# The order of the bands: the short top band third in place of first

## Chip, cores and metric

The kernel runs on all 8 cores of one Trainium2 chip. Each core takes two of the sixteen images; the weights are the same everywhere and the cores exchange nothing. The metric is device time in microseconds of the slowest core. Engines are called TensorE (PE, its weight loads PEld), VectorE (DVE), ScalarE (ACT), GpSimd (POOL) and SyncE (SP, which issues the DMAs).

## The reference

Two residual blocks follow each other on x of shape (16, 128, 56, 56), each on a group-normalised x:

```python
x = x + _L0_conv_ref(_gn(x), ...)   # grouped 3x3 conv k, per-pixel 3x3 kernels w applied to v, channel attention
x = x + _L1_conv_ref(_gn(x), ...)   # deformable 3x3 convolution, group norm, ReLU
```

The second block is where the change lies. A 3x3 convolution gives two offsets for each of 9 taps and each pixel. Each tap samples the image bilinearly at the displaced place (four corners, zero outside), and the 9 sampled images are contracted with the 9 tap matrices `deform_w`:

```python
samp = corner(y0, x0, (1-ty)*(1-tx)) + corner(y0, x0+1, (1-ty)*tx) + corner(y0+1, x0, ty*(1-tx)) + corner(y0+1, x0+1, ty*tx)
return jnp.einsum('bkhwc,ock->bohw', samp, weight.reshape(weight.shape[0], c, K))
```

Group norm over 4 channels, an affine map and a ReLU follow, and the input is added.

## The kernel before

A core works through its images 0 and 1 in one hand-written list of stages, `ORDER_OF_WORK`; every engine walks the list and issues what is its own, so the list sets the order in each engine's queue. Image 0's first block comes first, then image 1's first convolutions beside image 0's per-pixel kernel taps, then image 0's offsets, and then the deformable part of both images, with what is left of image 1's first block placed between its steps.

The deformable part cuts the 56 rows into 10 bands. The bands at the top and the bottom (0 and 9) have 8 rows, the others 5, and so 448 and 280 pixels (`START`, `SIZE`). `ORDER` gives the sequence in which the bands are worked; `band_of(g)` looks it up for global position g, which runs from 0 to 19 over both images (`BANDS`). Each row of a band is cut in the same way into 10 tiles of 8, 5, ..., 5, 8 columns.

Bilinear sampling is done as a matmul: for each tap a matrix S of 121 source pixels (a window of 11x11) by the band's pixels holds max(0, 1-|dy|) times max(0, 1-|dx|), the "hats", and the window's transposed pixels gT times S give the samples. A band passes through three stages in three successive steps, which run beside each other for three successive bands (`step` of each engine, `ring_uses`):

- Step g, hats of band g, tap by tap: TensorE writes dy and dx for all 121 sources into two PSUM banks (L1631, two matmuls in bf16), ScalarE takes absolute values in place (`distances`, L998, one tap ahead) and makes the x hat (`hat_x`, L1002), VectorE multiplies the y part on (`product`, L1335). The remaining cut at zero (`cut`) is ScalarE's for positions 0 to 3 (L1008, `ACT_CUTS`) and VectorE's afterwards (L1345). GpSimd copies the band's windows (`windows`, L845), TensorE transposes them (L1614) and VectorE moves them to gT (`sources`, L1355).
- Step g+1, samples: one TensorE matmul per tile and piece (L1592), read out of PSUM by ScalarE (`read_sample`, L976). A 5-row band has 10 pieces, an 8-row band 12, because the 64 pixels of a corner tile times 9 taps are more than 512 columns (`pieces`). Pieces 0 to 8 go with taps 0 to 8, the rest after tap 8.
- Step g+2, convolution: one share a tap (L1603), accumulated in one bank, read by ScalarE (L989), and its statistics by VectorE two taps into the step after that (`band_stats`).

In steps 0 to 3 the last four chunks of image 1's per-pixel kernel run beside each tap: TensorE expands the kernel (L1559 and L1560), VectorE multiplies (L1226) and adds pairs (L1232), GpSimd adds up (L832), ScalarE applies the ReLU of y (L953). Steps 4 to 9 hold image 1's attention, its x1 and its offset convolution (L1576). In step 12 VectorE and TensorE work out image 0's final group moments, and from step 13 ScalarE (L1030) and GpSimd (L862) finish its output, three chunks each in steps 13 and 14 and one in step 15.

What the order of the bands decides: which rows each position covers, the width of its instructions and its number of pieces, and which chunks of moved offsets the first hats of a position wait for (`new_chunks`: those of the band's own rows at positions 0 and 1, all the rest at position 2). The two PSUM banks 0 and 1, or 2 and 3, hold the hats alternately; samples and convolutions share banks 4 and 5, and samples have bank 7 as well at positions 4 to 6 and from 11 on (`bank_uses`). An 8-row band must stand at an even position, because the odd half of S has room for 5 rows alone.

Of the kernel before, what the change touches and what calls it, by code (L numbers as in the profile page):

```python
# [43 lines left out]
TILES = (HW - WIN) // TSTEP + 1  # L44
# [1 line left out]
SRC = WIN * WIN  # L46
START = [0] + [EDGE + TSTEP * i for i in range(TILES - 2)] + [HW - EDGE]
SIZE = [EDGE] + [TSTEP] * (TILES - 2) + [EDGE]
ORDER = list(range(TILES - 2)) + [TILES - 1, TILES - 2]
AXES = 2  # L50
OFFCH = AXES * TAPS
REP = 32
# [48 lines left out]
def band_of(g):  # L101

    return ORDER[g % TILES]

# [17 lines left out]
def new_chunks():  # L122
# [3 lines left out]
    for s in range(TILES):  # L126
        rows = range(START[ORDER[s]], START[ORDER[s]] + SIZE[ORDER[s]])
        chunks = set(range(CHUNKS)) if s == 2 else {r // ROWS for r in rows}
# [282 lines left out]
def build(nc, dram):  # L411
    x_d, out_d = dram["x"], dram["out"]
    ctx = ExitStack()
    with ctx:
# [390 lines left out]
        def _(pool):  # L805
# [13 lines left out]
            def take_wait(i):  # L819

                pool.tensor_tensor(idle[:, i % 4:i % 4 + 1], half_neg[:], half_neg[:], ALU.mult)  # L821
# [12 lines left out]
            def windows(g, k):  # L834
# [5 lines left out]
                if w >= 2:  # L840
                    pool.wait_ge(win_mm.sem, w - 1)
                y, x = 1 + TSTEP * ORDER[s], 1 + TSTEP * WIN_TILES * k
                take_wait(w)
# [621 lines left out]
        def _(pe):  # L1465
            mm = nc.tensor.matmul

            def bank_free(*use):

                for kind, *at in BANKS[use][1]:  # L1470
                    if kind in SMALLS:
                        pe.wait_ge(small_read.sem, SMALL[(kind, *at)] + 1)
                    elif kind == "ke":
                        pe.wait_ge(k_ready.sem, k_ready.value(at[0], at[1] + 1))
                    elif kind == "c1":
                        pe.wait_ge(v_ready.sem, v_ready.value(at[0], at[1] + 1))
                    elif kind == "em1":
                        pe.wait_ge(h_read.sem, h_read.value(at[0], at[1] + 1))
                    elif kind == "em2":
                        pe.wait_ge(em2_read.sem, em2_read.value(at[0], at[1] + 1))  # L1480
                    elif kind == "tap":
                        pe.wait_ge(prod_ready.sem, prod_ready.value(at[0], at[1] + 1))
                    elif kind == "off":
                        pe.wait_ge(off_rest.sem, off_rest.value(at[0], at[1] + 1))
                    elif kind == "hats":
                        pe.wait_ge(p_ready.sem, at[0] + 1)
                    elif kind == "sources":
                        pe.wait_ge(win_read.sem, at[0] + 1)
                    else:
                        pe.wait_ge(slot_read.sem, SLOT[(kind, *at)] + 1)  # L1490
# [127 lines left out]
            def step(g, t):  # L1618
                for q in hats_at(g, t):
                    d, s = divmod(q // TAPS, TILES)  # L1620
                    tap_q, at = q % TAPS, START[ORDER[s]] * HW
                    bank_free("hats", q)
# [192 lines left out]
```

## Time and profile before

| | us |
|---|---|
| median of 3 runs | 563.66 (563.60 to 563.72) |
| profiled execution | 563.47 |
| its span, slowest core (cores 559.7 to 561.7) | 561.7 |
| TensorE busy | 488.6 (87%) |
| VectorE busy | 363.2 (65%) |
| ScalarE busy | 348.3 (62%) |
| GpSimd busy | 191.6 (34%) |

The span runs from the first to the last instruction; the rest of the execution's time lies around it. The deformable steps fill the stretch from about 217 us to 529 us. The instructions named by L998, L1002, L1335, L1592, L1603 and L976 are its main groups on the page. In the tables below a step is the stretch from the first VectorE product (L1335) of its band to that of the next.

### The profile page before, as it was taken

Reading aid. Unit: us, or ns where it says so; the run is one execution under the profiler, and the core shown is the slowest. Engines: PE = TensorE matmul, PEld = TensorE weight load, DVE = VectorE, ACT = ScalarE, POOL = GpSimd, SP = SyncE. Lnnn points to the kernel's source line nnn. Section 1 sums busy time; section 2 is a strip of 40 time slices with the busy share of each in tenths; the row PEclk is TensorE's granted clock in tenths of the full one; section 3 lists DMA queues with packets and bytes.
Section 4 is the critical chain, followed back from the end, with each engine's and each line's share of the span. In section 5 each row is a group of like instructions: output and inputs, shape, how many; then the busy total and the mean of one; then the engine's idle time right before and its main releaser. Section 6 shows DMA issues by size and latency. Waiting matters only on the chain.

```text
span 561.7 us, 7920 instructions; the slowest of 8 cores (559.7 to 561.7 us)
## 1 busy us (share of the span) xinstructions
PE 488.6 (87%) x2512; PEld 313.3 (56%) x2512; DVE 363.2 (65%) x815; ACT 348.3 (62%) x805; POOL 191.6 (34%) x404
## 2 busy tenths in 40 slices
PE   0499999999576997889999899999999999999990
PEld 0344334555375343657777665544676767777760
DVE  3402377999877799866766986543756666666404
ACT  1255523343131017998998986756997999999723
POOL 1000004686763276663452633212112444222000
PEclk9999999999877998899999999999999999999996
DMA  8666634040000000000000000000000002000003
GB/s 196 187 148 164 152 78 115 23 115 29 6 1 2 2 13 12 1 2 1 0 1 2 0 2 3 2 15 5 7 1 0 2 1 116 1 1 2 0 1 118
DMA packets 10405, 21.45 MB, mean 38 GB/s; under 512 B 3189, under 2 KB 5257, under 8 KB 10232
## 3 DMA queue, kind: packets, MB, share of 16 engines
q1 hardware_dynamic: 10360, 20.89, 14.3%
q8 instruction: 23, 0.38, 0.3%
q14 instruction: 22, 0.18, 0.1%
HBM read 5.27 MB, written 3.21 MB: 15 GB/s over the span
## 4 chain that ended last, share of the span: by engine, by line
PE 56%; ACT 16%; DVE 14%; issue 7%; SPq 3%; DMA 2%; POOL 1%; ACTq 0%; POOLq 0%; DVEq 0%
PE pair L1592 10%; PE pair L1603 8%; PE pair L1631 6%; PE pair L1576 6%; PE pair L1523 6%; ACT pair L998 5%; PE pair L1559 5%; PE pair L1560 4%; ACT S L1002 3%; ACT sampled L976 3%; PE pair L1614 3%; PE pair L1495 2%; DVE S L1335 2%; DVE x L1275 2%; DVE S L1345 2%
## 5 line engine op out<-in xcount | busy, mean ns | idle before, releaser
L998 ACT ACTIVATE pair<-pair 121x560 f32<-121x560 f32 (+1 forms) x180 | 124.3, 690 | 32.1 <-PE pair L1631 31.9
L1335 DVE SCALAR_TENSOR_TENSOR S<-pair,S 121x280 f32<-121x280 f32 (+1 forms) x180 | 86.7, 481 | 71.9 <-ACT S L1002 70.7
L1592 PE MATMUL pair<-S,gT 121*128 121x225 f32 (+3 forms) x416 | 131.0, 398 | 1.1 <-DVE S L1345 0.5
L1603 PE MATMUL pair<-sampled,def_w 128*128 128x280 f32 (+2 forms) x378 | 123.3, 414 | 0.7 <-ACT sampled L976 0.7
L976 ACT ACTIVATE sampled<-pair 128x225 f32<-128x225 f32 (+2 forms) x208 | 84.2, 406 | 14.5 <-PE pair L1592 13.6
L1226 DVE SCALAR_TENSOR_TENSOR xp<-pair,gw,vp 128x448 f32<-128x448 f32 x119 | 77.7, 677 | 13.2 <-PE pair L1560 11.9
L1002 ACT ACTIVATE S<-pair 121x280 f32<-121x280 f32 (+1 forms) x180 | 79.1, 439 | 0.1
L1603 PEld LDWEIGHTS pair<-sampled,def_w 128*128 128x128 f32 x378 | 69.3, 189 | 13.7 <-issue 1.5
L1592 PEld LDWEIGHTS pair<-S,gT 121*128 121x128 f32 x416 | 67.2, 190 | 13.6 <-ACT sampled L976 3.4
L832 POOL TENSOR_TENSOR y_im<-y_im,xp 128x448 f32<-128x448 f32 x42 | 45.2, 1076 | 50.5 <-DVE xp L1232 45.3
L832 POOL TENSOR_TENSOR xp<-xp 128x448 f32<-128x448 f32 x42 | 46.0, 1096 | 31.3 <-DVE xp L1232 27.3
L1345 DVE TENSOR_SCALAR S<-S 121x280 f32<-121x280 f32 (+1 forms) x144 | 54.1, 375 | 0.0
L845 POOL COPY win<-xp 128x121 f32<-128x121 f32 x200 | 52.1, 300 | 0.0
L1631 PE MATMUL pair<-R,sel 101*121 101x280 bf16 (+1 forms) x180 | 42.6, 319 | 9.6 <-DVE S L1335 8.8
L1355 DVE COPY gT<-pair 121x512 f32<-121x512 f32 (+1 forms) x60 | 35.7, 595 | 16.1 <-PE pair L1614 14.3
L816 POOL TENSOR_TENSOR rstd<-var,half_neg 128x1 f32<-128x1 f32 x8 | 4.4, 550 | 120.6 <-DVE var L1126 120.6
L821 POOL TENSOR_TENSOR idle<-half_neg 128x1 f32<-128x1 f32 x60 | 12.4, 207 | 92.9 <-PE pair L1614 92.8
L1631 PE MATMUL pair<-y_im,sel 101*121 101x280 bf16 (+1 forms) x180 | 39.7, 302 | 3.2 <-DVE S L1335 2.9
L1631 PEld LDWEIGHTS pair<-R,sel 101*121 101x121 bf16 x180 | 19.9, 137 | 36.1 <-DVE S L1335 27.0
L1614 PEld LDWEIGHTS pair<-ident,win 128*121 128x121 f32 x200 | 31.4, 189 | 13.5 <-DVE gT L1355 5.2
L1523 PE MATMUL pair<-stage,ke_w_sb 96*32 96x448 f32 x336 | 37.5, 554 | 0.6 <-DMA stage<-xp 0.6
L1559 PE MATMUL pair<-h_im,inv_hi 128*128 128x448 f32 x63 | 33.6, 533 | 1.6 <-DVE gT L1355 0.9
(155 smaller groups left out, 675.4 us busy)
## 6 DMA issues: line engine op xcount, KB each, us to landing
stage<-xp SPq DMA_DIRECT2D x48, 130.2 KB, 2.4
stage<-xp SPq DMA_DIRECT2D x72, 72.2 KB, 2.1
x<-in_x SPq DMA_DIRECT2D x2, 896.0 KB, 7.5
out<-d_im SPq DMA_DIRECT2D x1, 1568.0 KB, 5.4
x<-in_x SPq DMA_DIRECT2D x2, 672.0 KB, 9.7
out<-vp SPq DMA_DIRECT2D x3, 448.0 KB, 3.7
def_w<-in_def_w SPq DMA_DIRECT2D x1, 576.0 KB
sel<-in_sel SPq DMA_DIRECT2D x1, 429.6 KB
```

The costliest lines, as they stand in the source:

```text
L832: pool.tensor_tensor(y, y, prod(n, (c * ADDS + j) % PROD_SLOTS), ALU.add).then_inc(added.sem, 1)
L976: nc.scalar.activation(samples_of(i)[:, t0:t0 + nt, at:at + n], src, ACT.Copy, scale=1.0 if i < ACT_CUTS else -1.0).then_inc(slot_read.sem, 1)
L998: nc.scalar.activation(both, both, ACT.Abs).then_inc(ax_ready.sem, 1)
L1002: nc.scalar.activation(s_tap(q), bank[2 * (q % 2)][0:SRC, 0:columns(q // TAPS)], ACT.Relu, scale=-1.0, bias=1.0).then_inc(hx_ready.sem, 1)
L1226: nc.vector.scalar_tensor_tensor(to, rows3(place[:, 0:CPX]), gw[:, 1, t:t + 1], shifted(vp_of[n], t, c), ALU.add, ALU.mult).then_inc(prod_ ...
L1335: nc.vector.scalar_tensor_tensor(to, bank[2 * (q % 2) + 1][0:SRC, 0:columns(q // TAPS)], -1.0, to, ALU.add, ALU.mult).then_inc(p_ready.sem, 1)
L1345: nc.vector.tensor_scalar(to, to, 0.0, None, ALU.min).then_inc(s_ready.sem, 1)
L1523: last = mm(place[i * QUARTER:(i + 1) * QUARTER, 0:CPX], ke_w[:, i, row, :], seen, start=row == 0, stop=row == COLS - 1)
L1559: mm(place, inv_hi[:, TAP_ORDER[p], :], chunk(h_of[n], c), start=True, stop=False)
L1592: mm(bank[BANKS["sample", i, k][0][0]][:, 0:nt * SIZE[b] * SIZE[j]], gT[:, j, :], s_of(i)[:, t0:t0 + nt, :, START[j]:START[j] + SIZE[j]], ...
L1603: last = mm(bank[BANKS["conv", i, p][0][0]][:, 0:n], def_w[:, t, :], samples_of(i)[:, t, at:at + n], start=t == 0, stop=t == TAPS - 1)
L1631: got = mm(bank[2 * (q % 2) + 1 - a][0:SRC, 0:n], sel[:, a * TAPS + tap_q, :], R_of[d][:, at:at + n], start=True, stop=True)
```

## The change

```diff
-ORDER = list(range(TILES - 2)) + [TILES - 1, TILES - 2]
+ORDER = [1, 2, 0, *range(3, TILES - 2), TILES - 1, TILES - 2]
```

Positions 0, 1, 2 of each image take bands 1, 2, 0 in place of 0, 1, 2. In both images the 8-row band 0 is thereby worked third. Positions 3 to 9 keep their bands: 3 to 7, 9, 8. Through `band_of` and `ORDER[s]` all engines follow: the columns of the hats and the rows of the offsets that they read, the window rows, the pieces of the samples, the rows of the convolution's output, and the chunks of offsets that position 0 (chunk 1 in place of 0) and position 1 (chunk 2 in place of 1) wait for.

## Rows read from the trace of the kernel before

**Rows 1.** Windows, steps 0 to 4: length, busy (instructions) PE, PEld, DVE, ACT, POOL; PEclk; DMA.

```profile
217.50:234.40 16.90, 13.37 (x45) 9.21 (x46) 14.49 (x27) 15.06 (x28) 9.37 (x20) 0.70 0.03 9
234.40:251.50 17.10, 15.50 (x72) 10.39 (x71) 12.22 (x24) 15.90 (x42) 10.18 (x23) 1.00 0.00 1
251.50:269.80 18.30, 18.30 (x86) 13.22 (x85) 12.14 (x24) 15.32 (x43) 8.25 (x17) 1.00 0.00 1
269.80:286.50 16.70, 16.50 (x86) 13.18 (x85) 12.77 (x25) 15.08 (x43) 9.28 (x20) 1.00 0.00 1
286.50:299.50 13.00, 12.68 (x69) 9.70 (x68) 8.75 (x27) 11.82 (x34) 4.67 (x22) 1.00 0.00 0
```

**Rows 2.** Windows of steps 10, 11, 12, 13, 14, 16 and 18.

```profile
391.60:407.50 15.90, 15.34 (x68) 10.01 (x68) 11.24 (x27) 14.80 (x32) 2.56 (x12) 1.00 0.03 8
407.50:422.00 14.50, 14.50 (x71) 10.68 (x70) 8.33 (x23) 13.55 (x34) 2.96 (x14) 1.00 0.00 1
422.00:437.20 15.20, 14.77 (x69) 10.18 (x68) 9.48 (x32) 11.74 (x32) 3.00 (x12) 1.00 0.00 1
437.20:451.00 13.80, 12.51 (x66) 9.35 (x65) 9.15 (x22) 12.88 (x35) 6.50 (x16) 1.00 0.01 2
451.00:465.00 14.00, 12.72 (x67) 9.65 (x66) 8.98 (x23) 13.07 (x35) 6.51 (x16) 1.00 0.00 0
...
477.80:489.80 12.00, 12.00 (x68) 9.71 (x67) 8.05 (x23) 11.22 (x32) 3.04 (x15) 1.00 0.00 1
...
502.00:516.80 14.80, 13.97 (x67) 10.00 (x66) 10.30 (x23) 14.39 (x32) 2.45 (x12) 1.00 0.00 1
```

**Rows 3.** ScalarE's groups by form: busy us, mean ns of one, idle before.

```profile
L998 ACT ACTIVATE pair<-pair 121x560 f32<-121x560 f32 x144 | 91.2, 633 | 23.0 <-PE pair L1631 22.7
L1002 ACT ACTIVATE S<-pair 121x280 f32<-121x280 f32 x144 | 59.0, 410 | 0.0
...
L998 ACT ACTIVATE pair<-pair 121x896 f32<-121x896 f32 x36 | 33.1, 920 | 9.1 <-PE pair L1631 9.1
...
L1002 ACT ACTIVATE S<-pair 121x448 f32<-121x448 f32 x36 | 20.0, 556 | 0.1
L1008 ACT ACTIVATE S<-S 121x280 f32<-121x280 f32 x27 | 12.1, 449 | 0.8 <-DVE S L1335 0.8
...
L1008 ACT ACTIVATE S<-S 121x448 f32<-121x448 f32 x9 | 5.0, 570 | 0.0
```

**Rows 4.** VectorE's products by form.

```profile
L1335 DVE SCALAR_TENSOR_TENSOR S<-pair,S 121x280 f32<-121x280 f32 x144 | 64.3, 446 | 53.0 <-ACT S L1002 52.0
...
L1335 DVE SCALAR_TENSOR_TENSOR S<-pair,S 121x448 f32<-121x448 f32 x36 | 22.4, 622 | 18.9 <-ACT S L1002 18.6
```

**Rows 5.** ScalarE in order of time, step 0: start us, duration us.

```profile
229.69 0.56 ACT L1008 ACTIVATE S<-S 121x448 f32<-121x448 f32 x1
...
231.42 0.57 ACT L1008 ACTIVATE S<-S 121x448 f32<-121x448 f32 x1
```

**Rows 6.** ScalarE in order of time, step 18.

```profile
502.99 0.58 ACT L1002 ACTIVATE S<-pair 121x448 f32<-121x448 f32 x1
...
504.24 0.42 ACT L976 ACTIVATE sampled<-pair 128x225 f32<-128x225 f32 x1
504.49 0.59 ACT L1002 ACTIVATE S<-pair 121x448 f32<-121x448 f32 x1
```

**Rows 7.** TensorE in order of time, step 2.

```profile
256.94 0.92 PE L1603 MATMUL pair<-sampled,def_w 128*128 128x448 f32 x2
...
257.90 0.36 PE L1560 MATMUL pair<-h_im,inv_lo 128*128 128x448 f32 x1
258.10 0.40 PE L1631 MATMUL pair<-R,sel 101*121 101x280 bf16 x2
258.34 0.56 PE L1592 MATMUL pair<-S,gT 121*128 121x225 f32 x2
258.73 0.92 PE L1603 MATMUL pair<-sampled,def_w 128*128 128x448 f32 x2
```

## The prediction

> **What bounds the kernel now.** I read the stretches first (busy time of each engine between the first VectorE product of one step and of the next), because the page's shares average over stages with different limits; then the groups by form for the price of an instruction of each width, and last the order of time inside single steps, to see which engine runs back to back there.
>
> A step runs 9 taps, so its length is 9 periods plus its ends. Step 0 has TensorE busy 13.4 us of 16.9 at a granted clock of 0.70 and ScalarE 15.1 us [rows 1]; inside it ScalarE goes from one cut to the next in 231.42 - 229.69 = 1.73 us without a pause [rows 5], so ScalarE sets the 448-column step. Step 2 is the opposite: TensorE is busy 18.30 of 18.30 us [rows 1], and its period from conv share to conv share is 258.73 - 256.94 = 1.79 us [rows 7]. In image 1, steps 16 and 18 show the clean cases: 12.0 us with everything narrow (TensorE busy throughout) and 14.8 us with a wide hat band [rows 2], where ScalarE's period is 504.49 - 502.99 = 1.50 us [rows 6].
>
> So three wide parts must be told apart, each on its own engine: wide hats (H) load ScalarE, wide samples (S) load TensorE and somewhat ScalarE, a wide conv (C) loads TensorE alone. A band brings H in its step, S in the next, C in the one after.
>
> **The change part by part.** No instruction is added or removed; ten steps change what they hold. Band 0's H, S, C go from steps 0, 1, 2 to steps 2, 3, 4, and in image 1 from 10, 11, 12 to 12, 13, 14. Prices:
>
> - H on ScalarE: distances 0.920 against 0.633 us, hat 0.556 against 0.410, cut (ScalarE's in steps 0 to 3 only) 0.570 against 0.449 [rows 3]: 0.29 + 0.15 + 0.12 = 0.55 us a tap, 5.0 us in image 0.
> - H on VectorE: 0.622 - 0.446 = 0.18 us a tap [rows 4].
> - On TensorE, from the starts in [rows 7]: the two narrow hat matmuls 258.34 - 258.10 = 0.24, a narrow sample 0.39, the tap's second half 0.20; the wide conv share with the tap's first half 0.96, so 0.76 and 0.20. A narrow conv share is 280/448 of that, 0.47; wide hats by the same ratio 0.38.
> - Periods of TensorE from these: narrow step 0.24 + 0.39 + 0.47 = 1.10; with wide conv 1.39; with taps of image 1, 0.40 more.
> - S in a clean step: 14.5 (step 11) against 12.0 (step 16) [rows 2], 2.5 us.
>
> Step by step, forecast with [low to high]:
>
> Step 0, 16.9 to 13.7 [12.9 to 15.0]. ScalarE's period falls to 1.73 - 0.55 = 1.18, so it no longer binds. VectorE, busy 14.5 us, loses 9 x 0.18 = 1.6 and needs 12.9, which is the low end; TensorE at half clock needs 2 x (0.24 + 0.40) = 1.28 a tap. All three close together, so I take 0.8 above the floor. The first wide hats used to start while VectorE still split the offsets, before product 0; the narrow ones start there too.
>
> Step 1, 17.1 to 15.1 [14.1 to 16.0]. S leaves. TensorE is not full there (15.5 of 17.1 us), so what counts is ScalarE's part of S: 13.55 busy in step 11 against 11.22 in step 16 [rows 2], 2.3 us. The first wide distances of step 2, at the end of step 1, give back 0.3. The period is then 1.18 and the narrow sample's 504.49 - 504.24 = 0.25 [rows 6], 1.43.
>
> Step 2, 18.3 to 19.7 [18.3 to 20.5]. C leaves and TensorE's period would be 1.10 + 0.40 + 0.14 (wide hats) = 1.64, but ScalarE now runs distances, hat, cut and sample: 1.73 + 0.25 = 1.98, nine times 17.8, with some 1.9 us for the ReLU of y, the conv read and the ends. ScalarE takes the bound over from TensorE and the 2.5 us of C are lost.
>
> Step 3, 16.7 to 19.4 [19.1 to 20.4]. TensorE is busy 16.5 of 16.7 us [rows 1], so S comes on top at its clean price, 2.5 us, with 0.2 for samples that have one PSUM bank fewer beside a conv.
>
> Step 4, 13.0 to 14.7 [14.4 to 15.5]. C raises TensorE's period from 1.10 to 1.39, 2.6 us; 1.0 us of the present step lies above the 12.0 of step 16 and is ScalarE's ReLU and sums, which the longer TensorE period covers mostly.
>
> Image 0: 82.0 to 82.6 us, +0.6.
>
> Step 9 into 10: the first hats of image 1 have nothing ahead of them; distances, hat and matmuls are narrower by 0.29 + 0.15 + 0.14, -0.6.
>
> Step 10, 15.9 to 14.6 [14.2 to 15.2]. Now H and C lie in one step and nearly hide each other: 15.9 against 14.8 for H alone [rows 2]. C alone is 12.0 + 9 x 0.29 = 14.6, -1.3.
>
> Step 11, 14.5 to 12.3 [12.0 to 12.6]: a clean step, with the first wide distances of step 12 at its end.
>
> Step 12, 15.2 to 15.5 [14.8 to 16.0]: H alone, 14.8 (step 18), plus the 0.7 us that image 0's group moments add (VectorE's short chain ahead of a product; 15.2 now against 12.0 + 2.5).
>
> Steps 13 and 14, 13.8 to 15.3 [14.5 to 16.3] and 14.0 to 15.1 [14.6 to 16.6]. Both hold three output ReLUs of image 0 on ScalarE, which cost 1.8 and 2.0 us over step 16 now, 0.6 to 0.7 each. With S step 13 is 14.5, with C step 14 is 14.6. TensorE's longer period then covers part of each ReLU: nothing exposed is the low end, all of it the high; I take 0.8 and 0.5 us, nearer to covered, since ScalarE's busy share in step 11 (13.6 of 14.5) leaves about a microsecond of room.
>
> Image 1: 73.4 to 72.8 us, with the 0.6 of the entry -1.2.
>
> Moved with the bands: the window copies of GpSimd (ten a step whatever the band, only their rows differ); the waits on moved offsets, which go to chunk 1 for step 0 and chunk 2 for step 1, both moved by SP in the first round, ahead of the second round, which VectorE splits just before product 0; no queue is passed by another. I cost these at nothing, since VectorE's split hides the moves; without that cover step 0 would begin later by a DMA's landing.
>
> Sum: +0.6 - 1.2 = -0.6 us against the profiled execution (563.47 us, span 561.7), so 562.9; the median lies 0.2 above that execution, so 563.1 us. Ends of the ten ranges, taken as independent, give 2.6 us to either side.
>
> **Rivals.**
>
> *The fill pays in full* (faster). Filling with a narrow band is right in principle: step 0 has no sampling and no conv to put beside its hats. If it reaches VectorE's floor (-0.8) and the ReLUs of steps 13 and 14 are wholly covered (-0.8 and -0.5), the time is 561.0 us. For it: TensorE at 13.4 of 16.9 us in step 0. Against it: the same 5.0 us of ScalarE come back in step 2, beside a sample, where ScalarE had only 3.0 us free [rows 1].
>
> *ScalarE's inserted work stays exposed* (slower). The output ReLUs of steps 13 and 14 and the ReLU of y in step 4 sit in ScalarE's queue ahead of a hat, so the product and the hat matmul after it wait. If the wide parts give them no cover, step 13 is 16.3, step 14 16.6 and step 4 15.5: +1.0, +1.5, +0.8 on the forecast, 566.4 us. It decides once a ReLU is longer than the slack that a tap's hat has before TensorE needs it. For it: today they are exposed almost wholly; against it: only in steps whose period is the short 1.10.
>
> *The clock* (slower). Step 0 ran at 0.70 of the clock on average, a mix of its two levels (1.2 and 2.4 GHz), the four after it at 1.00 [rows 1]; it is the step in which TensorE is busy for the smallest share, 13.4 of 16.9 us. A narrow step 0 gives TensorE less to do, and step 1 loses its wide samples. If half clock reached 7 us into step 1, TensorE's period there would be 2 x (0.24 + 0.39 + 0.40) = 2.06 against ScalarE's 1.43, 7 x (1 - 1.43/2.06) = 2.1 us lost: 565.2 us. Against it: with the clock back, TensorE works 1.03 of each 1.43 us in step 1, in gaps below half a microsecond. [...]
>
> **How the numbers follow.** No measurable change has 0.40, the full fill 0.36, exposed ScalarE work 0.14, the clock 0.10. This kernel's time can be told from no change beyond about 0.2%, 1.1 us. So faster 0.36, same 0.40, slower 0.24. The likeliest is the sum, 563.1 us, with 562.5 to 564.8 as its own range; 8 in 10 lie between 560.5 and 565.7, the 2.6 us of the bounds, which take in the full fill and the clock and leave out most of the exposed ScalarE work.
>
> **What would show it.** The stretches again: step 0 near 13.7 and step 1 near 15.1, step 2 with ScalarE and not TensorE full and a period near 1.98, step 3 full on TensorE, step 4 at 1.39 a tap; in image 1 steps 10 and 11 shorter by 3.5 together, 13 and 14 longer by 2.6. The forecast is wrong if step 2 stays near 18 (ScalarE overlaps better than its starts say), if step 0 stays above 15, or if the granted clock is below 1.00 in step 1.

## The result

| | us | against before, same chip |
|---|---|---|
| before, median of 8 runs | 563.69 (563.09 to 563.99) | |
| after, median of 8 runs | 561.84 (561.34 to 562.64) | 0.9971, 95% interval 0.9960 to 0.9981 |
| after, profiled execution | 562.64 | span 560.9 |

The kernel became 0.29% faster, 1.85 us. My forecast was 563.1 us with 560.5 to 565.7 as the range: the time lies inside it, but below the 562.5 to 564.8 of the case that I held likeliest, "no measurable change", and nearer to the rival "the fill pays in full" (561.0). In some executions the cores of one die show a lower granted clock and the time is 10 us or more longer; the medians here and below leave these out.

The page of after first: its head, TensorE's busy time, and the granted clock in 40 slices of the span (the second 7, the slice from 210 to 224 us, holds the entry to step 0; the dip ahead of it lies before the steps).

```profile
span 560.9 us, 7920 instructions; the slowest of 8 cores (558.1 to 560.9 us)
...
PE 488.7 (87%) x2512; PEld 313.0 (56%) x2512; DVE 362.8 (65%) x815; ACT 347.0 (62%) x805; POOL 191.5 (34%) x404
...
PEclk9999999999976997999999999999999999999995
```

Every engine's total is that of before within 1.3 us, so nothing was saved in work; only how the work overlaps can have changed. That is read step by step. Windows of after, core 5, steps 0 to 4 (columns as in [rows 1], whose steps they answer):

```profile
216.80:229.40 12.60, 10.16 (x45) 6.58 (x46) 12.47 (x26) 10.92 (x28) 7.88 (x18) 0.86 0.04 12
229.40:244.00 14.60, 13.36 (x69) 9.79 (x68) 12.04 (x24) 14.55 (x40) 10.64 (x22) 1.00 0.00 1
244.00:263.40 19.40, 18.45 (x86) 13.16 (x85) 14.06 (x24) 19.26 (x43) 9.80 (x22) 1.00 0.01 1
263.40:282.80 19.40, 18.96 (x89) 13.79 (x88) 12.47 (x25) 16.69 (x45) 9.44 (x22) 1.00 0.00 1
282.80:297.60 14.80, 14.80 (x69) 10.20 (x68) 8.75 (x27) 12.45 (x34) 4.06 (x20) 1.00 0.00 0
```

The same of steps 10 to 14, which answer the first five of [rows 2]:

```profile
389.10:403.80 14.70, 14.60 (x68) 9.85 (x67) 8.95 (x27) 11.78 (x32) 2.83 (x13) 1.00 0.04 10
403.80:416.10 12.30, 12.30 (x68) 9.91 (x67) 8.14 (x23) 11.45 (x32) 3.22 (x15) 1.00 0.01 1
416.10:432.60 16.50, 14.46 (x69) 10.15 (x68) 11.81 (x32) 14.42 (x32) 2.56 (x11) 1.00 0.00 0
432.60:447.70 15.10, 14.95 (x72) 10.81 (x71) 9.14 (x23) 14.84 (x37) 6.45 (x16) 1.00 0.01 1
447.70:462.30 14.60, 14.56 (x67) 9.79 (x67) 9.05 (x23) 13.60 (x35) 6.50 (x16) 1.00 0.00 1
```

The reader sees a different engine full in each: VectorE in step 0 (12.47 of 12.60), ScalarE in step 2 (19.26 of 19.40), TensorE in steps 4 and 11, and in step 12 no engine at all: TensorE, the busiest, stands idle for 2.0 of 16.5 us. In step 12 it is a wait, not work, that sets at least part of the length.

One core's windows are rounded to 0.1 us. For the balance I took each step's length on all eight cores (first product of a step to the first of the next) and their median (step 19 up to its last product):

| step | before | after | change | forecast change |
|---|---|---|---|---|
| 0 | 17.06 | 12.59 | -4.47 | -3.2 |
| 1 | 17.12 | 14.62 | -2.50 | -2.0 |
| 2 | 18.30 | 19.32 | +1.02 | +1.4 |
| 3 | 16.66 | 19.40 | +2.74 | +2.7 |
| 4 | 13.07 | 14.84 | +1.77 | +1.7 |
| 9 (its end, the entry to image 1) | 24.38 | 23.82 | -0.56 | -0.6 |
| 10 | 15.85 | 14.71 | -1.14 | -1.3 |
| 11 | 14.45 | 12.25 | -2.20 | -2.2 |
| 12 | 15.25 | 16.54 | +1.29 | +0.3 |
| 13 | 13.79 | 15.14 | +1.35 | +1.5 |
| 14 | 14.00 | 14.51 | +0.51 | +1.1 |
| all twenty | 310.12 | 307.96 | -2.16 | -0.6 |

The other steps agree within 0.02 us. The profiled executions differ by only 0.8 us, because what lies around the steps varies by more than that from core to core and run to run: after the last product 33.7 to 35.1 us pass. The steps are the sharper measure, and the experiments below are read by them.

### The profile page after: what moved, and what is told of

The parts are those of the page before. It is cut to its first block, busy times and chain, and to the rows that moved or that the text cites. A ratio compares the mean times of both kernels' runs of the same rounds, so it can differ in the third digit from the quotient of the medians.

```text
span 560.9 us, 7920 instructions; the slowest of 8 cores (558.1 to 560.9 us)
## 1 busy us (share of the span) xinstructions
PE 488.7 (87%) x2512; PEld 313.0 (56%) x2512; DVE 362.8 (65%) x815; ACT 347.0 (62%) x805; POOL 191.5 (34%) x404
## 4 chain that ended last, share of the span: by engine, by line
PE 53%; ACT 15%; DVE 13%; issue 8%; SPq 5%; DMA 2%; POOL 2%; ACTq 0%; POOLq 0%; DVEq 0%
PE pair L1592 10%; PE pair L1603 9%; PE pair L1631 6%; PE pair L1576 6%; ACT pair L998 6%; SPq L754 5%; PE pair L1559 4%; PE pair L1523 4%; PE pair L1560 3%; ACT S L1002 3%; ACT sampled L976 3%; PE pair L1614 3%; DVE x L1275 2%; DVE S L1335 2%; DMA x<-in_x 2%
## 5 line engine op out<-in xcount | busy, mean ns | idle before, releaser
L1603 PEld LDWEIGHTS pair<-sampled,def_w 128*128 128x128 f32 x378 | 69.3, 189 | 15.5 <-ACT sampled L976 2.1
L1355 DVE COPY gT<-pair 121x512 f32<-121x512 f32 (+1 forms) x60 | 35.7, 595 | 15.5 <-PE pair L1614 12.8
L1576 PE MATMUL pair<-xp,off_w 128*32 128x448 f32 x252 | 34.4, 551 | 0.6 <-DVE xp L1298 0.6
```

Of the source, the lines that this page charges most:

```text
L1576: last = mm(place[j * REP:(j + 1) * REP, 0:CPX], off_w[:, t, :], shifted(x, t, c), start=t == 0, stop=t == TAPS - 1)
L1603: last = mm(bank[BANKS["conv", i, p][0][0]][:, 0:n], def_w[:, t, :], samples_of(i)[:, t, at:at + n], start=t == 0, stop=t == TAPS - 1)
```

## The experiments

Each time stands against runs of before on the same chip, whose median was 564.1 to 564.3 us on the three chips used. A diff that leaves out lines says so.

### One image at a time

The order became a table of two, one for each image. First the new order in image 0 alone:

```diff
-ORDER = [1, 2, 0, *range(3, TILES - 2), TILES - 1, TILES - 2]
+ORDERS = ([1, 2, 0, *range(3, TILES - 2), TILES - 1, TILES - 2],
+          [*range(TILES - 2), TILES - 1, TILES - 2])
```

(Left out: the places that read `ORDER` take the table of their image.)

> The new order in image 0 alone, the old one in image 1. Theory (the fill pays): the two traces give image 0's steps 0 and 1 as 6.9 us shorter together and steps 2 to 4 as 5.4 longer, so this kernel is 1.4 us faster than before, 562.3, with steps 0 to 4 at 12.6, 14.6, 19.3, 19.4, 14.8. Rival (the forecast's own split: image 0 gives back more than the fill gains, +0.6, and image 1 brings the gain): 564.3.

Measured: 563.14 us, 0.9987 (0.9974 to 1.0001); the twenty steps sum to 308.72, 1.40 us under before. Then the new order in image 1 alone:

> The new order in image 1 alone. Theory: the entry from step 9 to step 10 gains 0.6 us, steps 10 and 11 gain 3.4, steps 12 to 14 lose 3.1, so 0.9 us faster than before, 562.8. Rival (all of the gain is in image 0's fill, and image 1's part is a wash because its pipeline is full when its first band comes): 563.7.

Measured: 563.95 us, 0.9996 (0.9983 to 1.0009); the steps sum to 309.44, 0.68 us under before. The times alone can't tell these from no change. The steps can: 1.40 + 0.68 = 2.08 against 2.16 with both, so the two images' parts add up within 0.1 us. Image 0, which I had priced as a loss of 0.6, is the larger gain.

### What sets step 0

VectorE was busy 12.47 of 12.60 us there. So I took work from it: the two `off_reach` reductions, which nothing waits for in that step, went to step 1.

```diff
-        at(0, 1 + 2 * i, ("off_reach", 0, i))
+        at(1, 1 + 2 * i, ("off_reach", 0, i))
```

> The changed kernel with image 0's two offset reductions on VectorE (0.6 us each) placed in step 1 in place of step 0. Theory: with the narrow band VectorE sets step 0 (12.5 of 12.6 us busy in the trace after), so step 0 falls to 11.4 to 11.6 us, step 1 (VectorE 12.0 of 14.6) stays at 14.6, and the time is 560.7. Rival: the half clock and TensorE's answer set step 0, and moving the reductions changes nothing, 561.8. A second rival: they only move, step 1 takes 15.8, 561.8.

Measured: 562.82 us, 0.9971 (0.9957 to 0.9985): the ratio of after itself. The theory fell: step 0 is 12.62 us by the medians, and step 1, which took the reductions, grows from 14.62 to 14.90. The same edit on the kernel before:

> The kernel before with the same two reductions placed in step 1. Theory: there ScalarE sets step 0 (period 1.73 us), VectorE waits for it, and nothing is gained: 563.6, step 0 at 16.9. Rival: VectorE's queue sets step 0 in both orders, 562.5, step 0 at 15.7.

Measured: 564.32 us, 1.0002 (0.9989 to 1.0015), as expected; step 0 is 16.92 us against 17.06. That VectorE's reductions do not hold step 0 in before is shown by this; that ScalarE does was not tested.

If not VectorE's work, then perhaps the order on ScalarE, which issues the distances of the tap after ahead of the cut of the tap before:

```diff
+                if g < ACT_CUTS and t:
+                    cut(q - 1)
                 for ahead in made:
                     distances(ahead)
-                if g < ACT_CUTS and t:
-                    cut(q - 1)
```

with the reductions moved:

> Kernel after, with two edits: the two off_reach reductions of image 0 stand in step 1 in place of step 0 (which alone left step 0 at 12.6 us), and ScalarE's cut of the tap before is issued ahead of the distances of the tap after. Theory (step 0 of the narrow band is held by a loop through two engines and two banks: product, hat matmul, distances, cut, hat, product; the cut stands in it only by its place): the cut leaves the loop, step 0 falls from 12.6 to about 11.2 us, ScalarE's 10.9 us of work near full, and the kernel takes about 1.3 us less than after, near 560.6 where after is 561.9. Rival (the half clock of TensorE at the entry and the matmuls' own time hold step 0): it stays at 12.4 to 12.6 us and the time with it, 561.8.

Measured: 562.28 us, 0.9968 (0.9955 to 0.9981); and without them moved:

> Kernel after, with ScalarE's cut of the tap before issued ahead of the distances of the tap after, and the two reductions left in step 0 (the run with both edits gave step 0 at 12.3 us, the reductions alone 12.6). Theory (in step 0 two limits stand close together, VectorE's 12.5 us of work and the order on ScalarE, so that taking one away leaves the other): step 0 stays at 12.5 to 12.7 us, steps 1 to 3 gain 0.1 to 0.2 us each, and the time is within 0.5 us of after. Rival (the order on ScalarE alone held it, and the reductions are hidden): step 0 falls to 12.3 us here too.

Measured: 562.70 us, 0.9971 (0.9959 to 0.9982). Step 0 has to be compared between cores with the same granted clock (0.86 in each of these rows). The reductions moved, core 5:

```profile
215.00:227.40 12.40, 10.21 (x45) 6.58 (x46) 11.56 (x24) 11.00 (x28) 7.83 (x18) 0.86 0.04 12
```

The cut first, core 3:

```profile
216.40:229.00 12.60, 10.14 (x47) 6.67 (x47) 12.47 (x27) 11.67 (x28) 7.89 (x18) 0.86 0.04 12
```

Both, core 5:

```profile
214.80:227.10 12.30, 10.09 (x46) 6.67 (x47) 11.66 (x25) 11.43 (x28) 7.85 (x18) 0.86 0.04 12
```

With the reductions moved VectorE gives up 0.9 us of work and the step gains 0.15; the new order on ScalarE alone gains nothing; both together gain 0.3, not the 1.4 that a single limit would have paid. So neither held the step by itself. Two limits within some 0.2 us of each other, as the last expectation had it, is the reading that fits (its small gains in steps 1 to 3 came as well, 0.04 to 0.23 us). A third limit stands 0.3 us below, for with both edits no engine is full (VectorE 11.66, ScalarE 11.43 of 12.30 us). What it is was not tried; the clock is a candidate, since in that run the two cores at 0.77 take 12.77 us and the six at 0.86 take 12.24 to 12.32.

### The wait in step 12

VectorE in order of time on core 5 of after, around the product of tap 6: the end of image 0's final moments stands ahead of it.

```profile
425.72 0.21 DVE L1126 TENSOR_SCALAR var<-gs_tmp 128x1 f32<-128x1 f32 x1
426.60 0.16 DVE L1390 TENSOR_TENSOR shift<-vecs,rstd 128x1 f32<-128x1 f32 x1 [0.66 <-POOL rstd L816]
...
427.11 0.61 DVE L1335 SCALAR_TENSOR_TENSOR S<-pair,S 121x448 f32<-121x448 f32 x1
```

The hat matmul of TensorE that waits for that product, in after:

```profile
427.77 0.59 PE L1631 MATMUL pair<-y_im,sel 101*121 101x448 bf16 x2 [1.35 <-DVE S L1335]
```

and in before:

```profile
432.30 0.45 PE L1631 MATMUL pair<-y_im,sel 101*121 101x280 bf16 x2 [0.43 <-DVE S L1335]
```

VectorE waits the same 0.66 us for GpSimd's root in both, with the same small operations around it; its line in before:

```profile
431.30 0.16 DVE L1390 TENSOR_TENSOR shift<-vecs,rstd 128x1 f32<-128x1 f32 x1 [0.66 <-POOL rstd L816]
```

TensorE loses 0.43 us to it in before, where it has a wide conv to work off, and 1.35 in after. To price it, the wait and the three small operations behind it (`d_shift`, until now the end of `d_scale`) went to tap 8 (left out: the lines that cut the function in two):

```diff
     at(TILES + 2, 5, ("d_scale", 0))
+    at(TILES + 2, 8, ("d_shift", 0))
```

> Kernel after, with the last part of image 0's final moments on VectorE (the wait for GpSimd's root and the three small shift operations, tap 5 of step 12) moved to tap 8 of step 12. Theory (VectorE stands idle 0.7 us for the root in front of a product, and TensorE runs dry behind it, 1.35 us: that is what step 12 gave above its forecast of 15.5): step 12 falls from 16.5 to about 15.7 us, step 13 stays at 15.1, and the kernel takes 0.7 us less than after. Rival (TensorE has the same work to do anyway, and step 13 repays what step 12 gains, or the tap of the wide band waits elsewhere): steps 12 and 13 together stay at 31.7 us, and the time is that of after.

Measured: 561.51 us, 0.9941 (0.9925 to 0.9956). Its steps 12 and 13, core 5:

```profile
417.40:432.80 15.40, 14.57 (x68) 10.08 (x67) 11.73 (x33) 14.51 (x32) 2.69 (x11) 1.00 0.00 1
432.80:448.10 15.30, 15.15 (x72) 10.93 (x72) 9.14 (x23) 14.81 (x37) 6.45 (x16) 1.00 0.01 1
```

Step 12 falls by 1.15 us by the medians, more than expected, and step 13 gives 0.2 back. Whether the wait was there at that price all along is told by the same edit on the kernel before:

> Kernel before, with the last part of image 0's final moments on VectorE (the wait for GpSimd's root and the three small operations) moved from tap 5 to tap 8 of step 12, which in after took 1.15 us off step 12 and gave 0.2 back in step 13. Theory (the wait is paid beside wide hats, whose 1.5 us period leaves VectorE's product no slack, and paid less beside the narrow hats and wide conv that step 12 holds in before; carried over unchanged it made my forecast of step 12 too low): step 12 falls by 0.4 to 0.7 us, from 15.25 to 14.6 to 14.8 us, and the time by the same. Rival (the wait was paid in full in before as well, and what was mis-sized in step 12 is the price of wide hats beside the rest of that step): step 12 falls by 1.0 to 1.3 us, to about 14.1 us, and the kernel takes 1.0 us less than before.

Measured: 563.59 us, 0.9998 (0.9984 to 1.0013); step 12, core 5:

```profile
420.80:435.40 14.60, 14.60 (x70) 10.28 (x69) 9.56 (x33) 11.76 (x32) 2.93 (x12) 1.00 0.00 1
```

By the medians it falls from 15.25 to 14.61, 0.64 us against 1.15. So the wait with its three operations cost 0.64 us beside narrow hats and a wide conv, and half a microsecond more beside wide hats. The 0.64 us is read from the steps; the time of that run can't tell it from nothing.

### A wait that costs nothing

In step 3 of after one gap between two products on core 5 is 4.08 us, the others 1.3 to 2.9: VectorE's copy of the window transposes waits 2.4 us for a piece of the samples.

```profile
278.65 0.69 DVE L1355 COPY gT<-pair 121x512 f32<-121x512 f32 x1 [2.43 <-PE pair L1592]
```

In the next run step 3 reads each copy one tap later.

```diff
-    return WIN_AT if g < CHUNKS - EARLY else (5, 8, TAPS)
+    return ((4, 8, TAPS) if g == 3 else WIN_AT) if g < CHUNKS - EARLY else (5, 8, TAPS)
```

> Kernel after, with the window transposes' copies of step 3 read one tap later each (taps 4, 8 and the end in place of the usual ones). Theory (in step 3 one product-to-product gap is 4.1 us where the others are 1.3 to 2.3: VectorE's window copy waits 2.4 us for a piece of the samples, and the hats behind it wait with it): the gap shrinks to about 2.2 us, step 3 falls from 19.4 to about 18.4 us and the kernel takes 0.5 to 1.0 us less. Rival (TensorE, 19.0 of 19.4 us busy in step 3, sets its length; the gap is only where its queue shows): step 3 stays at 19.2 to 19.5 us, and the time is that of after.

Measured: 562.84 us, 0.9971 (0.9953 to 0.9989); step 3, core 5:

```profile
264.60:284.10 19.50, 19.03 (x89) 13.86 (x88) 12.61 (x25) 16.69 (x45) 9.87 (x24) 1.00 0.00 1
```

The gap goes (2.56 us in its place) and the last one grows to 4.46; the step keeps its 19.4. The rival holds: TensorE is full, and closing the gap gains nothing. It is the opposite of step 12, and the busy share of TensorE differs as well: 18.96 of 19.4 us here, 14.46 of 16.5 there.

### The wide band in another place

Image 0's edge band goes two places later still, to step 4:

```diff
-ORDERS = ([1, 2, 0, *range(3, TILES - 2), TILES - 1, TILES - 2],
+ORDERS = ([1, 2, 3, 4, 0, 5, 6, 7, 9, 8],
           [1, 2, 0, *range(3, TILES - 2), TILES - 1, TILES - 2])
```

> Kernel after, with image 0's order 1, 2, 3, 4, 0, 5, 6, 7, 9, 8 (the edge band at step 4, with no second image's taps beside most of it) and image 1 as in after. Theory (a share of 1.1 to 1.3 us that the wide band puts on the steps beside the second image's taps is paid there in full, where ScalarE and TensorE are both full; in steps 4 to 6 TensorE alone is full and ScalarE has 2 us of room): the sum of steps 0 to 6 of image 0 falls from 110.0 to about 108.8 us, and the kernel takes about 1.2 us less than after. Rival (the wide band costs TensorE the same 5.5 us wherever it stands): the sum stays at 109.6 to 110.3 us, and the time is that of after.

Measured: 560.89 us, 0.9933 (0.9909 to 0.9958). Its steps 0 to 6, core 5:

```profile
218.70:231.70 13.00, 11.08 (x45) 7.54 (x46) 12.60 (x26) 10.88 (x28) 7.94 (x18) 0.74 0.04 11
231.70:246.00 14.30, 13.07 (x69) 9.57 (x69) 12.10 (x25) 14.19 (x40) 10.28 (x22) 1.00 0.00 1
246.00:262.60 16.60, 16.40 (x85) 13.10 (x84) 12.21 (x23) 14.97 (x43) 9.86 (x20) 1.00 0.01 1
262.60:279.80 17.20, 16.71 (x85) 13.31 (x84) 12.60 (x24) 15.45 (x43) 9.56 (x23) 1.00 0.00 1
279.80:295.50 15.70, 14.66 (x68) 9.94 (x67) 10.88 (x27) 15.09 (x34) 4.06 (x18) 1.00 0.00 0
295.50:311.90 16.40, 16.00 (x76) 11.41 (x77) 11.99 (x32) 14.71 (x38) 6.10 (x15) 1.00 0.01 2
311.90:326.60 14.70, 14.46 (x66) 9.66 (x65) 14.40 (x32) 13.64 (x36) 8.60 (x20) 1.00 0.00 0
```

By the medians steps 0 to 6 sum to 107.7 us, 2.3 less than after's 110.0 and more than the 1.2 expected; steps 7 and 8 return 0.4. In step 6 the wide conv costs 0.2 us (14.69 against 14.49): VectorE is full there with other work (14.40 of 14.7), and the conv fills room that TensorE had. The same conv cost 1.8 us in step 4 of after.

### A faster kernel

The order of the last run and the edits of the cut and of the late shift, as their diffs above, in one kernel:

> Kernel after, with three edits: image 0 in the order 1, 2, 3, 4, 0, 5, 6, 7, 9, 8; the cut ahead of the distances; the late shift in step 12. Theory (the gains lie in different steps and add: 1.9 us for the order, 0.95 for the shift, 0.3 to 0.5 for the cut): the sum of the twenty steps falls from 308.0 to about 304.8 us, and the kernel takes about 3.2 us less than after, 0.9914 of before. Rival (they share a limit, or the end of the kernel takes it back): 1.9 us less than after and no more, 0.994 of before.

Measured: 558.38 us, 0.9898 (0.9884 to 0.9912), faster than both kernels: the interval lies below that of after. The steps sum to 303.41, 4.55 us under after. Its steps 2 and 3, and its steps 6 to 8, core 5:

```profile
243.00:258.90 15.90, 15.76 (x86) 13.15 (x85) 12.07 (x24) 15.12 (x43) 9.28 (x20) 1.00 0.01 2
258.90:275.30 16.40, 16.26 (x85) 13.26 (x84) 12.39 (x24) 15.39 (x43) 9.56 (x20) 1.00 0.00 1
...
307.40:322.10 14.70, 14.46 (x66) 9.66 (x65) 14.40 (x32) 13.64 (x36) 8.61 (x20) 1.00 0.00 0
322.10:339.80 17.70, 16.53 (x94) 10.74 (x94) 12.85 (x34) 13.53 (x33) 6.63 (x17) 1.00 0.01 3
339.80:360.90 21.10, 20.47 (x123) 11.36 (x122) 11.57 (x24) 15.42 (x33) 4.42 (x15) 1.00 0.01 4
```

It gained 1.4 us more than expected, and the steps say where: the cut first is worth 0.75 us in each of steps 2 and 3 here (16.66 to 15.90, 17.20 to 16.45), where hats are narrow, and was worth 0.1 and 0.2 in after's, where step 2 has ScalarE full and step 3 TensorE. One reading above is thereby limited: step 2 of the run before had TensorE busy 16.40 of 16.60 us and still gave 0.75, and TensorE's busy time fell with it to 15.76 us for 86 instructions in place of 85. So a busy share near one does not prove that TensorE sets the length; in step 3 of after it was the run that showed it.

Last, the wide band later still:

```diff
-ORDERS = ([1, 2, 3, 4, 0, 5, 6, 7, 9, 8],
+ORDERS = ([1, 2, 3, 4, 5, 6, 0, 7, 9, 8],
           [1, 2, 0, *range(3, TILES - 2), TILES - 1, TILES - 2])
```

> As combo4, with image 0 in the order 1, 2, 3, 4, 5, 6, 0, 7, 9, 8 (the wide band's hats in step 6, its samples in step 7, its conv in step 8, beside the other edge band's hats). Theory (a wide conv and wide hats in one step nearly hide each other, so that the conv costs nothing in step 8): steps 4 to 8 sum to 1.5 to 2.5 us less than with the order of combo4. Rival (TensorE is already full in step 8 with image 1's small convolutions, so that the conv costs its 2.5 us there): the same sum within 1 us, and the time is that of combo4.

Measured: 559.82 us, 0.9925 (0.9912 to 0.9938), slower than the run before it by 2.3 us in the steps. Its steps 6 to 8, core 5:

```profile
302.90:320.80 17.90, 14.55 (x67) 10.16 (x67) 16.05 (x34) 17.09 (x36) 8.86 (x22) 1.00 0.01 1
320.80:340.30 19.50, 19.15 (x98) 11.64 (x98) 12.49 (x34) 15.17 (x34) 5.97 (x15) 1.00 0.01 2
340.30:363.50 23.20, 22.85 (x122) 11.28 (x121) 11.42 (x24) 15.70 (x33) 4.73 (x16) 1.00 0.02 5
```

The theory fell. The rival's reason holds: step 8 is full on TensorE, and the conv costs 2.1 us in it though wide hats stand beside it. Its sum does not: steps 4 to 8 take 2.8 us more than in the run before, not the same within 1 us. The hats in step 6, where ScalarE and VectorE have other work (17.09 and 16.05 of 17.90 us), cost 3.4 us (17.89 against after's 14.49), those in step 4 of the run before 2.65 (15.72 against 13.07 without). Two wide parts in one step nearly hid each other in step 10 of before, where no third thing filled an engine; here they did not.

## Why the prediction was right and wrong

**Right in its mechanism for more than half of the steps.** Six of the eleven came within 0.2 us (3, 4, the entry, 10, 11, 13), and in the five whole steps among them TensorE is full or nearly so, which is what their sums were built on. The moved waits on offsets cost nothing, as assumed: step 0 begins 215.3 to 217.6 us into the span in after, 215.2 to 217.5 in before. In step 2 ScalarE took over the bound with the very period that I had summed, 1.98 us from cut to cut (250.09 to 252.05 is 1.96). ScalarE in order of time, step 2 of after:

```profile
250.09 0.69 ACT L1008 ACTIVATE S<-S 121x448 f32<-121x448 f32 x1
250.55 0.48 ACT L976 ACTIVATE sampled<-pair 128x225 f32<-128x225 f32 x1
250.79 0.68 ACT L1002 ACTIVATE S<-pair 121x448 f32<-121x448 f32 x1
251.22 1.06 ACT L998 ACTIVATE pair<-pair 121x896 f32<-121x896 f32 x1
252.05 0.71 ACT L1008 ACTIVATE S<-S 121x448 f32<-121x448 f32 x1
```

**Mis-sized: step 0, by 1.1 us (13.7 against 12.59).** The step of the argument that failed is "All three close together, so I take 0.8 above the floor". Engines that are each nearly full did not add their waits up: VectorE is busy 12.47 of 12.60 us. The other 0.4 us is the floor itself: I took from VectorE only its nine narrower products, 1.6 us, while its busy time in the step fell by 14.49 - 12.47 = 2.0 [rows 1], with 26 instructions in place of 27. Even as a floor it was not VectorE's alone, as the runs on step 0 show. Some 0.3 us of the 1.1 hang on the clock: the cores with the lower granted clock take 12.85 to 12.98 us (last section).

**Mis-sized: steps 1 and 2, by 0.5 and 0.4 us.** In step 1 I took ScalarE's part of S, 2.3 us as between steps 11 and 16, off the present length. ScalarE's work fell by only 15.90 - 14.55 = 1.35 us [rows 1], and yet the step fell by 2.50: ScalarE, busy 15.90 of 17.10 us before, is now full (14.55 of 14.60), so its pauses went as well. In step 2 the 1.9 us for ReLU, conv read and ends were 1.5. All three terms of image 0 erred to the same side, and so a gain of 1.4 us was forecast as a loss of 0.6. The 0.8 of step 0 and the 1.9 of step 2 were allowances that I chose and did not read from a row. So was the 0.2 for the missing PSUM bank in step 3; that step came as forecast, but no run shows this term by itself.

**Wrong: step 12, by 1.0 us the other way.** "Plus the 0.7 us that image 0's group moments add" carried the price of a wait from one neighbour to another. The wait is the same 0.66 us on VectorE, but with its three operations it costs what TensorE can't cover: 0.64 us in before, 1.15 in after. That explains 0.5 of the 1.0. The rest stays in step 12 when the wait is moved (15.39 us there, against the 14.71 of step 18, whose hats are wide and which has no moments). The trace of that run says where: the products of taps 5 and 6 start 427.19 - 424.99 = 2.20 us apart on core 5, against 508.85 - 507.24 = 1.61 in its step 18, and what stands between them in step 12 alone are the four small operations ahead of the wait. They were not moved on their own, so their price is argued from the trace and not shown by a run.

**Step 14, 0.6 better than forecast.** TensorE is full there (14.56 of 14.60) and the step is at the low end, where nothing of the output ReLUs is exposed. Step 13 is not: 15.14 against the 14.5 of a clean wide sample.

**The rivals.** "The fill pays in full" is the one that nearly came: step 0 went below its floor and step 14 to its low end, while step 13 and the wait in step 12 kept the time from 561.0. "ScalarE's inserted work stays exposed" did not come: steps 4, 13 and 14 are 14.84, 15.14 and 14.51 against its 15.5, 16.3 and 16.6. "The clock" went the other way. It asked for half clock in step 1, and the granted clock is 1.00 there (cores 4 and 5). The Trainium skill (TensorE: Matmul & The Clock Gate, section HAM oscillation) describes a matmul loop that waits for a DMA in every round and starts each next round at half clock. Step 1 has waits in it too (TensorE busy 13.36 of 14.60 us), the longest 0.7 us on core 5, and shows no fall; a wait for a DMA in every round, the page's case, does not stand in these steps.

**The chances.** My largest was on "no measurable change", and by the forecast's own 1.1 us it did not come: the time fell by 1.85. With allowances of 0.8 and 1.9 us chosen and not read, the two ends of image 0's sum lay on both sides of zero, and the middle of it was no better supported than its low end. That the time lies inside the range is in part luck: the range is 5.2 us wide, and the 2 us by which image 0 was forecast too slow were half made up by the 1.0 us by which step 12 was forecast too fast.

## What to carry to other kernels

Price a moved part by what stands beside it in its new place: the same wide conv cost 0.2 us in a step where VectorE was full, 1.8 where TensorE was, and the same 0.66 us wait cost 0.64 us or 1.15. Before mending a gap, look whether an engine is full in that step: where one was (step 3) the gap only moved, and where none was (step 12) closing it shortened the step. The share alone is a hint and no proof: with TensorE busy 16.40 of 16.60 us another order on ScalarE still took 0.75 us off. Where a step has several engines nearly full, as step 0 here, start from the fullest one's own work as the length, and do not expect much from relieving one of them alone.

## What was not expected of the hardware

I had thought that a narrower step 0 would keep the clock low for longer, since it gives TensorE less to do. The clock was low for less. Core 5 of before, in stretches of 2 us through step 0:

```profile
221.50:223.50 2.00, 2.00 (x6) 1.07 (x6) 1.49 (x4) 1.98 (x4) 0.00 (x0) 0.50 0.07 22
223.50:225.50 2.00, 2.00 (x9) 1.72 (x8) 2.00 (x4) 2.00 (x5) 0.81 (x1) 0.50 0.06 18
225.50:227.50 2.00, 2.00 (x8) 1.33 (x7) 1.89 (x4) 1.47 (x3) 0.25 (x1) 0.72 0.00 0
227.50:229.50 2.00, 0.42 (x3) 0.04 (x1) 1.21 (x3) 2.00 (x5) 1.08 (x2) 1.00 0.00 0
229.50:231.50 2.00, 1.83 (x8) 1.67 (x9) 1.49 (x4) 2.00 (x5) 2.00 (x5) 0.63 0.00 0
231.50:233.50 2.00, 2.00 (x9) 1.65 (x8) 1.95 (x4) 1.96 (x6) 1.41 (x2) 0.51 0.00 0
```

The granted clock is back at 1.00, its 2.4 GHz level, in the stretch from 227.5; TensorE works there for only 0.42 of 2 us, waiting for a product, and in the next two stretches the clock is 0.63 and 0.51, the latter near its 1.2 GHz level. The wait:

```profile
229.67 0.69 PE L1631 MATMUL pair<-R,sel 101*121 101x448 bf16 x2 [1.75 <-DVE S L1335]
```

In after, core 5, the same step:

```profile
217.00:218.00 1.00, 0.69 (x4) 0.48 (x4) 1.00 (x3) 0.20 (x1) 1.00 (x3) 1.00 0.00 0
218.00:222.00 4.00, 3.66 (x14) 2.63 (x14) 3.99 (x9) 3.73 (x10) 1.94 (x9) 0.57 0.07 21
222.00:224.00 2.00, 1.71 (x9) 0.83 (x7) 2.00 (x5) 1.60 (x5) 1.06 (x1) 1.00 0.08 23
224.00:229.40 5.40, 4.10 (x22) 2.65 (x22) 5.28 (x12) 5.38 (x15) 3.69 (x6) 1.00 0.01 3
```

One fall, and then 1.00 to the end, though TensorE is busy for a smaller part of what follows (4.10 of 5.40 us) than in before's falling stretch after its gap. The long gap went with the wide hats: in step 0 of after TensorE never waits as long as 0.7 us on any core. But the gap alone does not decide it. On core 7 of before TensorE waits 1.43 us at the same place and the clock does not fall a second time, while after the 1.53 to 1.75 us of the other seven cores it does; what tells them apart is not shown. Step 0 of before, core 7:

```profile
216.20:232.60 16.40, 12.73 (x45) 7.75 (x46) 14.20 (x26) 14.90 (x28) 9.34 (x20) 0.79 0.03 9
```

It takes 16.44 us, the other seven 16.90 to 17.23. So the second fall cost 0.5 to 0.8 us, and by this estimate about as much of the 4.47 us that step 0 gained went through the clock, and not through the narrower band's work itself. Within after the clock is worth less: three of its cores have a granted clock of 0.74 to 0.76 in step 0 and 12.85 to 12.98 us, the five at 0.86 have 12.58 to 12.59; 0.3 to 0.4 us.
